# A transformer layer between two expert FFNs: causal masking moved to GpSimd, extra router products, projections respread, normalisation on ScalarE

## The chip, the cores and the metric

One core of a Trainium2 chip runs the whole program in one launch. The core has five engines with queues of their own: TensorE (PE in the profile, its weight loads PEld), VectorE (DVE), ScalarE (ACT), GpSimd (POOL) and SyncE (SP, which issues DMAs). The metric is device time in microseconds of one execution; the time before is the median of three runs, 1092.49 us (1091.41 to 1092.67).

## The reference

Input x has 32 sequences of 256 tokens of 128 values in float32. Each residual step normalises first, without learned scale.

```python
x = x + 0.5 * ffn(layernorm(x))
x = x + attn(layernorm(x))
x = x + 0.5 * ffn(layernorm(x))

def ffn(x):                # 4 groups of 2 experts, width 256
    macro = sigmoid(x @ macro_w)                      # best group of 4, its score normalised
    micro = sigmoid(einsum('td,gde->tge', x, micro_w))  # both experts of the group, normalised
    w = macro_top1[:, :, None] * micro_top2
    h = silu(einsum('td,edf->tef', x, gate_w)) * einsum('td,edf->tef', x, up_w)
    return einsum('te,tef,efd->td', w, h, down_w)

def attn(x):               # 16 heads of 8
    q, k, v = x @ Wq.T + bq, x @ Wk.T + bk, x @ Wv.T + bv
    blk = idx // 64 * 64
    masked = (qb >= kb) & (k_idx - q_idx - 2 * (kb - qb) >= 1)
    a = softmax(where(masked, -inf, q k^T * scale))
    return (a @ v) @ Wo.T + bo
```

In words, the mask lets a query see its own block of 64 keys up to itself, all of the later blocks and none of the earlier ones.

## The kernel before

The program runs in stages: router, sort and FFN; then the attention; then a second sort and FFN. Each engine has one function per stage, with all order written out by hand through semaphores.

The **router** (`router` on each engine) takes sixteen times four tiles of 128 tokens: TensorE transposes them (L1182), ScalarE copies the result to SBUF (L655), TensorE multiplies by 12 router columns (L1190), ScalarE copies the logits out (L658); VectorE takes statistics beside it. ScalarE also casts gate and up weights late in this loop (L662, L665), and GpSimd subtracts their high halves. The **sort** gives each token a place in slots of 128 tokens of one group, 68 slots; the **FFN** gathers a slot by indirect DMA, runs it through float32r products of 512 columns (L1229 to L1231), and scatters it. The sums go to `x1_dram` with mean and variance of each row.

The **attention** handles a sequence ("batch" b) at a time, two batches being a pair n; u is the place in the pair. For a pair, `norm_pair` (L1046, VectorE) normalises 4 tiles, `xn_transposes` and `project`/`project_v` (L1281 to L1297, TensorE) make q, k and v in PSUM bank A, which is used in a fixed order counted by `use_xnT`, `use_q` and so on; ScalarE evacuates each (L699 to L718). GpSimd splits q and k into three bfloat16 parts (`split`, L573: cast, subtract, cast, subtract) and spreads v (`place_v`, L584); SP writes the parts to DRAM and reads them back stacked by head.

For each batch, TensorE forms scores twice. `unit_max` (L1308) makes them query by key, two batches ahead, in 12 units over three PSUM banks; VectorE adds a mask and takes row maxima (L1065, `maxima`), then negates and splits them (`split_negmax`, L1070); they go back through TensorE (L1304) and a DMA as extra rows of the q stack. `unit_scores` (L1324) makes key by query scores with the maxima already subtracted, four groups of heads with three units each, over two banks. The first product of a unit adds the mask: identity times `mask_kq`, 256 columns (L1330) or 512 (L1338). ScalarE takes the exponential (L761, `exps`) and `weigh_values` (L1346, TensorE) multiplies by v, one group after the next group's scores; it waits for the exponentials (`st_free`). Group 3 of a batch is weighed at the start of the next iteration. Then come the copy of PV (L767), division, output projection, residual, statistics and second router for earlier batches.

All projections of pair n + 3 and v of pair n + 1 stand in the second batch (u = 1) of pair n:

```python
v=u == 1 and (not known(n) or n + 1 < PAIRS),
a=u == 1 and (not known(n) or n + 3 < PAIRS),
```

PE and DVE unroll their loop over batches; ACT, POOL and SP loop with `Fori` (`attention_loop`, L336).

Of the kernel before, what the change touches and what calls it, by code (L numbers as in the profile page):

```python
# [21 lines left out]
P = 128  # L22
# [36 lines left out]
def macaron(nc, x, wq, bq, wk, bk, wv, bv, wo, bo, attn_scale, macro_w, micro_w, gate_w, up_w, down_w, out,  # L59
            row_dram, x1_dram, part_dram):  # L60
    with ExitStack() as ctx:
# [15 lines left out]
        mask_kq = sb("mask_kq", [P, 4 * P], BF16)  # L77
# [24 lines left out]
        part_no = sb("part_no", [P, 1])  # L102
# [23 lines left out]
        ln1_rstd = sb("ln1_rstd", [P, NT])  # L126
        norm_space = sb("norm_space", [P, 2 * 1024])
# [88 lines left out]
        x1_in = [sem(f"x1_in{i}") for i in range(8)]  # L216
        ln1_done = sem("ln1_done")
# [16 lines left out]
        st_free = sem("probs_ready")  # L234
        pv_done = sem("pv_done")
# [45 lines left out]

        def first(n):
            return isinstance(n, int) and n == 0

        def use_xnT(n):
            return 4 * n if isinstance(n, int) and n < 3 else 6 * n - 4

        def use_q(n):
            return use_xnT(n) + 1

        def use_k(n):
            return use_xnT(n) + 2

        def last(n):
            return isinstance(n, int) and n == PAIRS - 1

        def use_v(n):
            if first(n):
                return 3
            return 6 * n + 4 if last(n) else 6 * n + 7  # L300

        def use_nm(n, u):
            if first(n):
                return (7, 11)[u]
            if isinstance(n, int) and n >= PAIRS - 2:
                return 6 * n + 6 + 2 * u - 3 * (n - PAIRS + 2)
            return 6 * n + 6 + 5 * u
# [13 lines left out]
        def stages(i, v):  # L321
# [8 lines left out]
                v=u == 1 and (not known(n) or n + 1 < PAIRS),  # L330
                vcopy=u == 0 and (not known(n) or 1 <= n < PAIRS),
                a=u == 1 and (not known(n) or n + 3 < PAIRS),
# [3 lines left out]
        def attention_loop(eng, iteration):  # L336

            for v in range(4):
                iteration(0, v)
            with eng.Fori(1, BATCH // 4 - 2) as i:  # L340
                for v in range(4):
                    iteration(i, v)
            for i in range(BATCH // 4 - 2, BATCH // 4):
                for v in range(4):
                    iteration(i, v)
            for v in range(2):
                iteration(BATCH // 4, v)
# [41 lines left out]
        def _(sp):  # L389
# [12 lines left out]
            def store_rows(r):  # L402
                sp.wait_ge(rt_rows, r + 1)
                table = row_dram[r].rearrange("(t p) c -> p t c" if r else "(p t) c -> p t c", p=P)
                for c in range(8):
                    sp.dma_start(table[:, 8 * c:8 * c + 8, :], rows[:, 8 * c:8 * c + 8, :]).then_inc(rows_out, 16)
# [35 lines left out]
            def attention():  # L442
                all_scattered(0)
                for c in range(8):
                    sp.dma_start(rows[:, 8 * c:8 * c + 8, 0:XROW],
                                 x1_tiles[:, 8 * c:8 * c + 8, :]).then_inc(x1_in[c], 16)
# [26 lines left out]
                attention_loop(sp, iteration)  # L473
# [8 lines left out]
        def _(pool):  # L482
# [19 lines left out]
            step(g.tensor_copy(part_no[:, :], pos_i[:, 0:1]))  # L502
# [11 lines left out]
            for m, sign, open_, shut in ((mask_qk, 1, (slice(0, BLK), slice(BLK, P)), (slice(BLK, P), slice(0, BLK))),  # L514
                                         (mask_kq, -1, (slice(BLK, P), slice(0, BLK)), (slice(0, BLK), slice(BLK, P)))):
                step(g.memset(m[:, :], 0.0))
                step(g.affine_select(out=m[:, 0:P], in_=m[:, 0:P], compare_op=ALU.is_ge, fill=BIG, base=0,
                                     pattern=[[-sign, P]], channel_multiplier=sign))
                step(g.memset(m[open_[0], open_[1]], 0.0))
                step(g.memset(m[shut[0], shut[1]], BIG))  # L520
            for k in range(1, 4):
                step(g.tensor_copy(mask_kq[:, k * P:(k + 1) * P], mask_kq[:, 0:P]))
# [26 lines left out]
            def ffn(r):  # L549
# [16 lines left out]
                pool.wait_ge(rows_out, 16 * 8 * (r + 1))  # L566
# [6 lines left out]
            def split(src, part, n, c, part_sem):  # L573

                c -= 6
                g.tensor_copy(part[:, 0, :], src[:, :]).then_inc(split_step, 1)  # L576
                pool.wait_ge(split_step, 6 * n + c + 1)
                g.tensor_tensor(rest[:, :], src[:, :], part[:, 0, :], ALU.subtract).then_inc(split_step, 1)
                wait_apart(pool, split_step, 6 * n + c + 2)
                g.tensor_copy(part[:, 1, :], rest[:, :]).then_inc(split_step, 1)  # L580
                pool.wait_ge(split_step, 6 * n + c + 3)
                g.tensor_tensor(part[:, 2, :], rest[:, :], part[:, 1, :], ALU.subtract).then_inc(part_sem, 1)

            def place_v(n):  # L584

                wait_apart(pool, a_free, use_v(n) + 1)
                if not first(n):
                    wait_apart(pool, pv_done, 8 * n)
# [6 lines left out]
            def pair(n, out_before, r_before):  # L595
# [4 lines left out]
                if out_before is None:  # L600
                    return
                pool.wait_ge(part_out[r_before], out_before)
                wait_apart(pool, a_free, use_q(n) + 1)
                split(qf, q_part, n, 0, q_split)
                pool.wait_ge(q_split, n + 1)
                wait_apart(pool, a_free, use_k(n) + 1)
                split(kf, k_part, n, 3, k_split)
# [12 lines left out]
            def attention():  # L620
                constant_rows()
                pool.wait_ge(w_in, 16 * N_WEIGHTS)
                pair(0, None, 0)
                pair(1, 32, 0)
                place_v(0)
                pair(2, 32, 1)

                def iteration(i, v):
                    b, n, u, r, has = stages(i, v)
                    if has["vcopy"]:  # L630
                        place_v(n)
                    if has["a"]:
                        pair(n + 3, 32 * (i + 1 + 1), r)

                attention_loop(pool, iteration)
# [9 lines left out]
        def _(act):  # L645
# [21 lines left out]
            def sort(r):  # L667
# [3 lines left out]
                def numbers(i, w):  # L671
# [3 lines left out]
                    s_.mul(slot_num[:, mine, 0, :], slot_hot[:, mine, :], part_no[:, 0:1]).then_inc(inv_part, 1)  # L675
# [5 lines left out]
            def ffn(r):  # L681
# [15 lines left out]
                slots_in_order(body)  # L697

# [35 lines left out]
            def attention():  # L734
                act.wait_ge(bias_step, 1)
                evac_xnT(0, 0)
                evac_q(0)
                evac_k(0)
                evac_v(0)
                evac_xnT(1, 1)  # L740
                evac_q(1)
                evac_k(1)
                evac_negmax(0, 0)
                evac_xnT(2, 0)
                evac_q(2)
# [17 lines left out]
                def iteration(i, v):  # L763
                    b, n, u, r, has = stages(i, v)
                    if has["prev"]:
                        act.wait_ge(pv_done, 4 * b)
                        s_.copy(pv_s[:, :, :], PV[:, :].rearrange("p (a q) -> p a q", a=2)).then_inc(pv_out, 1)  # L767
                    if has["v"]:
                        evac_v(n + 1)
                    if has["main"]:  # L770
                        exps(b, 0)
                    if has["a"]:
                        evac_xnT(n + 3, 1 - r)
                    if has["main"]:
                        exps(b, 1)
                    if has["a"]:
                        evac_q(n + 3)
# [11 lines left out]
                    if has["a"]:  # L789
                        evac_k(n + 3)  # L790
# [6 lines left out]
                    if has["main"]:  # L797
# [3 lines left out]
                        exps(b, 3, (2,))  # L801

                attention_loop(act, iteration)
# [736 lines left out]
```

## Time and profile before

| | us |
|---|---|
| median of three runs | 1092.49 |
| the profiled execution | 1092.43 |
| its span, first to last instruction | 1090.7 |
| router | 0 to 46.5 |
| sort, first FFN | 46.5 to 92, 92 to 294 |
| attention, set-up and loop | 294 to 359, 359 to 835 |
| sort, second FFN | 835 to 886, 886 to 1090.7 |

Over the span PE is busy 86%, DVE 73%, ACT 48%, POOL 44%; by engine the chain that ended last is 66% PE and 25% DVE. These shares are averages over stages with different limits. Starts and lengths in the rows below are microseconds from the span's start. A group that lies on the chain of waits is what the end was waiting for at that moment; matmuls are pipelined, so a piece of the chain can be shorter than the instruction.

### The profile page before, as it was taken

What the parts mean: (1) busy time and instruction counts of PE and PEld (TensorE: products, weight loads), DVE (VectorE), ACT (ScalarE), POOL (GpSimd) and SP (SyncE); (2) the same over time, 40 slices, a digit from 0 to 9 for tenths busy, and PEclk for the clock granted to TensorE, in tenths of its full rate; (3) what the DMA queues carried; (4) which work ended last, traced back from release to release, by engine and by line L of the source; (5) the groups of instructions that cost most, each with busy time, mean ns of one, the idle gap of its engine ahead of it and who ended that gap; (6) DMA issues with size and microseconds to landing.
All of it is one profiled execution on the core that took longest, in us unless ns stands there. A gap on an engine that the chain in (4) does not pass through costs nothing.

```text
span 1090.7 us, 26829 instructions
## 1 busy us (share of the span) xinstructions
PE 937.3 (86%) x8158; PEld 734.4 (67%) x8222; DVE 801.2 (73%) x3881; ACT 522.3 (48%) x1089; POOL 475.8 (44%) x557
## 2 busy tenths in 40 slices
PE   7726999999646899999999999999995269999996
PEld 7614888888612666666666676766663148888885
DVE  7295777777446889888888988888854966666663
ACT  2322444444210466666666666666663234444442
POOL 2434777777643033233332223332000357767773
PEclk9999999999955799999999999999998569999998
DMA  9030111111173333433333343333300611111110
GB/s 282 1 159 23 47 46 48 47 48 47 50 200 115 98 112 102 118 105 101 95 102 116 119 118 113 105 104 109 89 4 1 159 25 48 47 43 51 47 45 18
DMA packets 70236, 90.19 MB, mean 83 GB/s; under 512 B 9148, under 2 KB 59972, under 8 KB 65120
## 3 DMA queue, kind: packets, MB, share of 16 engines
q1 hardware_dynamic: 61408, 71.46, 22.2%
q0 software_dynamic: 8704, 17.13, 5.9%
q8 instruction: 72, 1.18, 0.5%
q14 instruction: 52, 0.43, 0.1%
HBM read 58.88 MB, written 30.22 MB: 82 GB/s over the span
## 4 chain that ended last, share of the span: by engine, by line
PE 66%; DVE 25%; issue 4%; DMA 2%; ACT 1%; SPq 0%; POOL 0%; DVEq 0%; POOLq 0%; ACTq 0%
DVE bank L1065 13%; PE bank L1267 11%; PE bank L1229 6%; PE bank L1231 6%; PE bank L1230 6%; PE bank L1240 5%; PE bank L1358 4%; PE bank L1315 3%; DVE maxs L1065 3%; PE bank L1290 3%; PE bank L1334 2%; PE bank L1190 2%; DVE prob L943 2%; PE bank L1341 2%; PE bank L1361 2%
## 5 line engine op out<-in xcount | busy, mean ns | idle before, releaser
L1065 DVE CUSTOM_DVE_ANT_0 bank<-bank,mask_qk 128x256 f32<-128x256 f32 (+1 forms) x1024 | 329.7, 389 | 74.9 <-PE bank L1315 53.1
L761 ACT ACTIVATE prob<-bank 128x512 f32<-128x512 f32 x384 | 223.3, 598 | 66.9 <-PE bank L1334 49.8
L554 POOL DMA_INDIRECT prob<-token_rows,ids x136 | 138.9, 1021 | 49.0 <-issue 38.3
L689 ACT ACTIVATE ffn_space<-bank 128x512 f32<-128x512 f32 x136 | 81.6, 600 | 160.6 <-PE bank L1231 160.6
L1031 DVE SCALAR_TENSOR_TENSOR ffn_space<-ffn_space,prob,bank 128x256 f32<-128x256 f32 x272 | 117.7, 474 | 38.8 <-ACT ffn_space L689 29.8
L1267 PE MATMUL bank<-down_s,ffn_space 128*128 x1088 | 144.2, 275 | 1.0 <-DVE norm_space L1038 0.9
L1065 DVE DVE_READ_ACCUMULATOR2_ANT maxs<- 128x1 f32 x1024 | 142.3, 139 | 0.0
L1267 PEld LDWEIGHTS bank<-down_s,ffn_space 128*128 128x128 f32 x1088 | 132.2, 192 | 1.9 <-issue 1.7
L695 ACT COPY ffn_space<-bank 128x256 f32<-128x256 f32 x272 | 88.0, 375 | 73.3 <-PE bank L1240 73.3
L1315 PE MATMUL bank<-k_stack,q_stack 72*128 72x256 bf16 x512 | 98.1, 285 | 9.3 <-DMA k_stack<-qk_parts 6.5
L1334 PE MATMUL bank<-q_stack,k_stack 74*128 74x256 bf16 x512 | 99.3, 275 | 0.0
L561 POOL DMA_INDIRECT x<-norm_space,ids x68 | 68.9, 1014 | 46.1 <-DVE norm_space L1002 24.7
L561 POOL DMA_INDIRECT out<-norm_space,ids x68 | 68.9, 1013 | 42.0 <-issue 28.3
L576 POOL CAST ffn_space<-ffn_space 128x512 bf16<-128x512 f32 x30 | 18.3, 610 | 153.1 <-ACT ffn_space L706 150.3
L1038 DVE TENSOR_TENSOR norm_space<-prob,bank 128x128 f32<-128x128 f32 x136 | 39.2, 288 | 61.8 <-PE bank L1267 61.5
L598 POOL TENSOR_TENSOR rows<-rows,bo_s 128x512 f32 (+1 forms) x16 | 20.4, 1276 | 145.0 <-DVE norm_space L1052 134.8
L1240 PE MATMUL bank<-ident,ffn_space 128*128 128x128 f32 x544 | 81.6, 273 | 0.0
L1358 PE MATMUL bank<-prob,v_aug 128*32 128x256 f32 x1024 | 81.5, 390 | 0.0
L1240 PEld LDWEIGHTS bank<-ident,ffn_space 128*128 128x128 f32 x544 | 67.8, 141 | 17.9 <-issue 0.2
L1330 PE MATMUL bank<-mask_kq,identb 128*128 128x256 bf16 x256 | 71.1, 278 | 0.0
L979 DVE TENSOR_SCALAR norm_space<-prob 128x128 f32<-128x128 f32 x136 | 46.7, 344 | 29.3 <-DMA prob<-token_rows,ids 28.8
L1229 PE MATMUL bank<-gate_hi,snT_hi 128*128 x136 | 65.5, 482 | 1.1 <-DVE snT_lo L991 0.7
(187 smaller groups left out, 1952.4 us busy)
## 6 DMA issues: line engine op xcount, KB each, us to landing
q_stack<-qk_parts SPq DMA_DIRECT2D x96, 192.0 KB
k_stack<-qk_parts SPq DMA_DIRECT2D x96, 192.0 KB
qk_parts<-ffn_space SPq DMA_DIRECT2D x32, 384.0 KB, 5.9
token_rows<-rows SPq DMA_DIRECT2D x16, 528.0 KB, 6.0
rows<-x SPq DMA_DIRECT2D x8, 520.0 KB, 7.2
rows<-in_x SPq DMA_DIRECT2D x8, 512.0 KB, 7.1
prob<-token_rows,ids POOLq DMA_INDIRECT x136, 2.6
x<-norm_space,ids POOLq DMA_INDIRECT x68, 2.3
```

What stands on the lines that cost most here:

```text
L554: g.indirect_dma_start(slot_rows[:, u, :], None, row_dram[r][:, :], bass.IndirectOffsetOnAxis(ap=ids[:, s:s + 1], axis=0), bounds_check=TO ...
L561: g.indirect_dma_start(FFN_DST[r][:, :], bass.IndirectOffsetOnAxis(ap=ids[:, s:s + 1], axis=0), slot_out[:, u, 0:FFN_COLS[r]], None, bound ...
L695: s_.copy(hidT[:, 1 - w, cols], HT[1 - w][:, cols]).then_inc(f_hTs, 1)
L761: s_.activation(dst, src[:, :], ACT.Exp).then_inc(st_free, 1)
L1031: ins = v_.scalar_tensor_tensor(hid[:, w, h], silu[:, w, h], slot_rows[:, u, W0 + e:W0 + e + 1], UP[w][:, h], ALU.mult, ALU.mult)
L1065: ins = v_.tensor_tensor_reduce(src[:, j * keys:(j + 1) * keys], src[:, j * keys:(j + 1) * keys], mask_qk[:, 0:keys], 1.0, LEAST, ALU.add, ...
L1229: t_.matmul(dst[:, :], snT_hi[:, w, :], hi[:, col], start=True, stop=False)
L1240: ins = t_.transpose(HT[1 - w][:, c * P:(c + 1) * P], hid[:, 1 - w, c * P:(c + 1) * P], ident[:, :])
L1267: ins = t_.matmul(Y[:, 0:C], hidT[:, w, c * P:(c + 1) * P], down_s[:, bass.ds(two_before + c * P, P)], start=(c == 0), stop=(c == FCH - 1))
L1315: ins = t_.matmul(dst[:, j * SEQ:(j + 1) * SEQ], q_stack[r][0:KMAX, u, h, 0:P], k_stack[r][0:KMAX, u, h, :], start=True, stop=True)
L1334: ins = t_.matmul(both[:, j, :], k_stack[r][0:KROWS, u, h, P:SEQ], q_stack[r][0:KROWS, u, h, :], start=False, stop=(j == 1), skip_group_ch ...
L1358: t_.matmul(dst[:, 0:SEQ], v_aug[:, 2 * u + 1, h, :], prob1[:, h % 8, :], start=(k == 0), stop=False, skip_group_check=True)
```

## The change

The score masks leave TensorE. GpSimd sets the masked probabilities to zero after the exponential, with two affine selects for each group of four heads, and `weigh_values` waits for that (`masked`). So that one triangle serves the whole tile of two blocks, the two blocks of 64 tokens in each tile are stored swapped while the attention runs: rows are loaded and stored in halves. v, xn and q of later pairs are made in the first batch of a pair, k in the second, and bank A's order is now a list. GpSimd's split is cut in halves and threaded between the masks. The normalisation of x is made by ScalarE as scale times x plus shift; VectorE makes scale and shift once. In the router, TensorE multiplies identities into a spare bank (`keep_busy`). All loops over batches are unrolled.

```diff
+            if n + 1 < PAIRS:
+                bank_a_order.append(("v", n + 1))
+            if n + 3 < PAIRS:
+                bank_a_order.append(("xnT", n + 3))
+            if n + 1 < PAIRS:
+                bank_a_order.append(("nm", n + 1, 0))
+            if n + 3 < PAIRS:
+                bank_a_order += [("q", n + 3), ("k", n + 3)]
+            if n + 1 < PAIRS:
+                bank_a_order.append(("nm", n + 1, 1))
...
+                v=u == 0 and n + 1 < PAIRS,
+                xq=u == 0 and n + 3 < PAIRS,
+                k=u == 1 and n + 3 < PAIRS,
...
+                    for here, there in halves(1):
+                        sp.dma_start(rows[here, 8 * c:8 * c + 8, 0:XROW],
+                                     x1_tiles[there, 8 * c:8 * c + 8, :]).then_inc(x1_in[c], 16)
...
+            def mask_probs(b, g4):
+
+                h = 4 * (g4 % 2)
+                pool.wait_ge(st_free, 12 * b + 3 * g4 + 2)
+                g.affine_select(out=prob1[:, h:h + 4, P:SEQ], in_=prob1[:, h:h + 4, P:SEQ], compare_op=ALU.is_ge,
+                                fill=0.0, base=0, pattern=[[0, 4], [1, P]], channel_multiplier=-1)
+                pool.wait_ge(st_free, 12 * b + 3 * g4 + 3)
+                g.affine_select(out=prob0[:, h:h + 4, :], in_=prob0[:, h:h + 4, :], compare_op=ALU.is_ge,
+                                fill=0.0, base=0, pattern=[[0, 4], [1, P]],
+                                channel_multiplier=-1).then_inc(masked, 1)
...
+                    if n >= 1:
+                        place_v(n)
+                    mask_probs(b, 0)
+                    mask_probs(b, 1)
+                    if ahead:
+                        add_bias(n + 3)
+                    mask_probs(b, 2)
+                    mask_probs(b, 3)
+                    if ahead:
+                        q_high(n + 3)
+                    mask_probs(b + 1, 0)
+                    if ahead:
+                        q_low(n + 3)
+                    mask_probs(b + 1, 1)
+                    if ahead:
+                        k_high(n + 3)
+                    mask_probs(b + 1, 2)
+                    if ahead:
+                        k_low(n + 3)
+                    mask_probs(b + 1, 3)
...
+            def norm_pair(n):
+
+                if n > 0:
+                    act.wait_ge(a_full, use_xnT(n - 1) + 1)
+                for k in range(4):
+                    t = 4 * n + k
+                    ins = s_.activation(xn[:, 0, k, :], tile(rows, t, 0, C), ACT.Identity,
+                                        bias=ln1_shift[:, t:t + 1], scale=ln1_rstd[:, t:t + 1])
+                ins.then_inc(ln1_done, 1)
...
+                def keep_busy(count):
+                    for _ in range(count):
+                        t_.matmul(spare[:, :].rearrange("p (k c) -> p k c", k=4), identb[:, :],
+                                  identb[:, :].unsqueeze(1).to_broadcast([P, 4, P]), start=True, stop=True)
+
                 pe.wait_ge(ident_ready, 1)
+                keep_busy(8)
...
                         ins.then_inc(r_xnT, 1)
+                    keep_busy(1)
...
                         ins.then_inc(r_log, 1)
+                        keep_busy(1)
...
-                    t_.matmul(both[:, :, P:SEQ], identb[:, :], mask_kq[:, 0:2 * P].rearrange("p (h q) -> p h q", h=2),
-                              start=True, stop=False, skip_group_check=True)
...
-                    t_.matmul(dst[:, :], identb[:, :], mask_kq[:, :], start=True, stop=False, skip_group_check=True)
...
-                pe.wait_ge(st_free, 12 * b + 3 * g + 3)
+                pe.wait_ge(masked, 4 * b + g + 1)
...
                         if g == 1:
...
+                            if has["v"]:
+                                project_v(n + 1, 1 - r)
+                            if has["k"]:
+                                project(wk_s, use_k(n + 3), 1 - r)
                         if g == 2:
+                            if has["xq"]:
+                                xn_transposes(n + 3)
...
                         if g == 3:
...
                             if has["prev"]:
                                 project_out(b)
+                            if has["xq"]:
+                                project(wq_s, use_q(n + 3), 1 - r)
```

ScalarE's queue follows: `evac_v` and `evac_k` stand after the exponentials of group 1, `evac_xnT` before those of group 3, `evac_q` and then `norm_pair(n + 4)` at the end of the iteration.

## Rows read from the trace of the kernel before

**Rows 1.** Busy time (and instructions) of each engine by stretch, granted clock, DMA share, GB/s:
```profile
...
core 0: us, PE busy (x) PEld busy (x) DVE busy (x) ACT busy (x) POOL busy (x), PEclk, DMA share, GB/s
0.00:46.50 46.50, 40.36 (x194) 39.90 (x194) 19.58 (x141) 17.38 (x36) 15.19 (x43) 1.00 0.55 166
...
359.00:371.00 12.00, 11.74 (x73) 8.09 (x76) 8.90 (x53) 6.05 (x10) 0.00 (x0) 0.52 0.45 130
465.50:495.32 29.82, 28.55 (x330) 20.56 (x333) 25.79 (x164) 19.65 (x38) 9.34 (x13) 1.00 0.37 109
...
```

**Rows 2.** Chain that ended last, in the router: start us, us, what:
```profile
...
14.58 0.94 PE bank L1182 x4
15.52 1.51 PE bank L1190 x8
...
41.70 1.90 ACT up_hi L665
...
```

**Rows 3.** The same chain in one pair of batches of the attention loop:
```profile
...
465.50 1.09 PE bank L1295 x8
...
466.81 0.11 PE bank L1330
...
469.12 0.44 PE bank L1374 x4
...
470.66 0.31 PE bank L1338
...
472.20 1.05 PE bank L1290 x2
...
475.46 0.91 PE bank L1290 x2
...
477.81 0.35 PE bank L1401 x4
...
480.15 0.57 PE bank L1358 x8
...
480.94 0.43 PE bank L1358 x8
481.37 0.22 PE bank L1361 x8
...
```

**Rows 4.** VectorE in that pair, in order: start us, us, instruction [idle before]:
```profile
...
481.96 0.30 DVE L1065 CUSTOM_DVE_ANT_0 bank<-bank,mask_qk 128x128 f32<-128x128 f32 x1 [0.16 <-PE bank L1320]
...
492.03 1.11 DVE L1052 TENSOR_SCALAR norm_space<-rows,ln_rstd 128x128 f32<-128x128 f32 x4
493.26 0.43 DVE L1065 CUSTOM_DVE_ANT_0 bank<-bank,mask_qk 128x256 f32<-128x256 f32 x1
...
496.67 0.30 DVE L1065 CUSTOM_DVE_ANT_0 bank<-bank,mask_qk 128x128 f32<-128x128 f32 x1 [1.15 <-PE bank L1320]
...
```

**Rows 5.** ScalarE in that pair, in order: start us, us, instruction [idle before]:
```profile
...
473.30 0.78 ACT L706 ACTIVATE ffn_space<-bank,bqs_s,scale_s 128x512 f32<-128x512 f32 x1 [1.47 <-PE bank L1290]
...
476.90 0.69 ACT L712 ACTIVATE ffn_space<-bank,bk_s 128x512 f32<-128x512 f32 x1
...
495.39 0.59 ACT L767 COPY pv_s<-bank 128x512 f32<-128x512 f32 x1 [1.75 <-PE bank L1361]
...
```

**Rows 6.** Groups on GpSimd by line and shape: xcount | busy us, mean ns | idle:
```profile
...
L578 POOL TENSOR_TENSOR ffn_space<-ffn_space 128x512 f32<-128x512 f32 x30 | 34.7, 1156 | 2.4
...
L576 POOL CAST ffn_space<-ffn_space 128x512 bf16<-128x512 f32 x30 | 18.3, 610 | 153.1 <-ACT ffn_space L706 150.3 <-POOL ffn_space L582 2.4
...
L598 POOL TENSOR_TENSOR rows<-rows,bo_s 128x512 f32 x10 | 12.8, 1280 | 102.0 <-DVE norm_space L1052 91.9 <-DMA qk_parts<-ffn_space 10.2
...
L517 POOL TENSOR_SCALAR_AFFINE_SELECT mask_qk<-mask_qk 128x128 f32<-128x128 f32 x1 | 0.3, 293 | 0.1
...
```

**Rows 7.** TensorE in order, attention set-up (first row) and start of the second FFN:
```profile
...
317.17 2.07 PE L1290 MATMUL bank<-norm_space,wq_s 128*128 128x512 f32 x2 [0.68 <-ACT norm_space L701]
...
886.64 0.79 PE L1229 MATMUL bank<-gate_hi,snT_hi 128*128 x1 [0.44 <-issue]
...
888.94 0.61 PE L1231 MATMUL bank<-up_hi,snT_lo 128*128 x1
...
889.41 0.48 PE L1229 MATMUL bank<-gate_hi,snT_hi 128*128 x1
...
```

More of the change, by code:

```diff
@@ L329, in stages, with attention_loop @@
                 prev2=not known(b) or b >= 2,
-                v=u == 1 and (not known(n) or n + 1 < PAIRS),
-                vcopy=u == 0 and (not known(n) or 1 <= n < PAIRS),
-                a=u == 1 and (not known(n) or n + 3 < PAIRS),
+                v=u == 0 and n + 1 < PAIRS,
+                xq=u == 0 and n + 3 < PAIRS,
+                k=u == 1 and n + 3 < PAIRS,
                 write=u == 0 and (not known(n) or n + 2 < PAIRS),
             )
[L336 to L347, printed above, removed]
+        def attention_loop(iteration):
+            for b in range(BATCH + 2):
+                iteration(b // 4, b % 4)
         def slots_in_order(body):
@@ L405, in store_rows @@
                 for c in range(8):
-                    sp.dma_start(table[:, 8 * c:8 * c + 8, :], rows[:, 8 * c:8 * c + 8, :]).then_inc(rows_out, 16)
+                    for here, there in halves(r):
+                        sp.dma_start(table[there, 8 * c:8 * c + 8, :],
+                                     rows[here, 8 * c:8 * c + 8, :]).then_inc(rows_out, 16)
             def all_scattered(r):
@@ L622, in attention @@
                 pool.wait_ge(w_in, 16 * N_WEIGHTS)
-                pair(0, None, 0)
-                pair(1, 32, 0)
-                place_v(0)
[L626 to L630, printed above, removed]
-                        place_v(n)
-                    if has["a"]:
-                        pair(n + 3, 32 * (i + 1 + 1), r)
-                attention_loop(pool, iteration)
+                add_bias(0)
+                add_bias(1)
+                q_high(1)
+                q_low(1)
+                k_high(1)
+                k_low(1)
+                place_v(0)
+                add_bias(2)
+                q_high(2)
+                q_low(2)
+                k_high(2)
+                k_low(2)
+                for n in range(PAIRS):
+                    b = 2 * n
+                    ahead = n + 3 < PAIRS
+                    if n >= 1:
+                        place_v(n)
+                    mask_probs(b, 0)
[16 more added lines that the diff above has]
+                    mask_probs(b + 1, 3)
             sort(0)
@@ L1153, in iteration @@
                         split_negmax(b + 2)
-                for b in range(BATCH + 2):
-                    iteration(b // 4, b % 4)
+                attention_loop(iteration)
             router()
```

169 lines of the change are left out of this document (78 added, 91 removed).

## The prediction

> **What bounds the kernel now.** I read the busy times by stage first, then the chain of waits, then each engine's order of time in one pair. The profiled execution took 1092.43 us, its span 1090.7, the median of the three timed runs is 1092.49; the sum is made against 1092.4 us, with 1.7 us around the span. The sorts and FFNs keep their instructions, so it is made in the router and the attention [rows 1].
>
> In the router the chain is TensorE alone: four tiles cost 0.94 us of transposes and 1.51 us of eight narrow products, 2.45 us, sixteen times [rows 2]. The granted clock is printed as 1.00 there [rows 1], but in the attention four such transposes take 0.44 us and four such products 0.35, so 0.70 for eight [rows 3]. The factor is two: I take the engine to be at 1.2 GHz throughout the router, whatever the print says.
>
> In the attention's loop a pair of batches takes 29.82 us [rows 1], and its halves have different limits. From 465.50 to 481.59 us the chain stays on TensorE: this batch carries all projections of the pair (v 1.09 us, transposes of xn 0.44, q 1.05, k 0.91) [rows 3]. From 481.96 us it runs on VectorE, which searches the row maxima two batches ahead: 10.07 us from the third unit until the maxima are negated and the normalisation begins, 1.23 until the first unit of the next batch, 3.41 until the third, which waits behind 1.09 us of v products; 14.71 in all [rows 4]. GpSimd is busy for 9.34 of 29.82 us [rows 1].
>
> **The change part by part.**
>
> *The score masks leave TensorE.* A batch drops eight products of 256 columns (0.11 us of chain each) and four of 512 (0.31): 2.1 us, 4.2 a pair [rows 3]. The batch that TensorE bounds falls from 16.1 to 14.0 us before anything is moved, below VectorE's 14.7; so most of the 4.2 us cannot come back. VectorE is late next.
>
> *The projections are spread.* The first batch of a pair gets v, xn and q (2.58 us), the second k (0.91). Without masks and projections a batch has 16.1 − 2.1 − 3.5 = 10.5 us of TensorE work, with its share 13.1 and 11.4; both lie under VectorE's cycle. In that cycle two things change. A 512-column mask product stands between the negated maxima and the first unit; I take 0.23 us off (bounds 0.11 and 0.31, the two pieces of [rows 3]): 1.23 becomes 1.00. Between first and third unit stand q in the first batch and nothing in the second: 3.41 − 1.09 + 1.05 = 3.37, and 2.32. The cycles are 10.07 + 1.00 + 3.37 = 14.44 us and 13.39 us. ScalarE now moves v and xn between exponentials of the first batch; I add 0.15 us for a score bank that comes free late (bounds 0 and 0.59, one such move [rows 5]): 14.6.
>
> *The triangle on GpSimd.* Sixteen affine selects of 128x512 a pair are added, and value weighing waits for them instead of for the exponentials. The trace has the select at 128x128 alone, 0.293 us. At 128x512 a cast takes 0.610 and the dearest instruction, the bias add, 1.280; four selects of 128 would be 1.17 [rows 6]. I take 0.62, as the select, like the cast, reads one tensor; the ends are 0.293 and 1.28. The total is 9.34 + 16 × 0.62 = 19.3 us a pair, no bound by itself.
>
> The queue is another matter: GpSimd runs in order, and the split of q and k is now threaded between the masks. In the batch from 465.50 us the first weighing was over, and q began, at 472.20 [rows 3]: 6.7 us, or 5.2 without v and xn (VectorE sets the pace, so I leave the masks in). In the new second batch k follows (0.91) and its evacuation (0.69 [rows 5]); the split of k can begin at about 7.0. Behind it queue half of that split (0.61 + 1.16 [rows 6] and gaps, 1.9), the masks of group 2 (1.3), the other half (1.95) and the masks of group 3 (1.3): ready at 13.5. Weighing of group 3 is wanted at 13.39 − 0.65 = 12.74, its pieces being 0.43 and 0.22 [rows 3]. So it waits 0.8 us; behind it in TensorE's queue is the third maxima unit, and VectorE waits for that. The second batch becomes 14.2 us. In the first, nothing is split ahead of the last mask, and q's 1.05 us gives time; I charge nothing.
>
> By the Trainium skill, GPSIMD Engine Reference, section 3.1 (Elementwise — side-by-side cycle accounting), a loop on this engine does 1.8 cycles per element at best, 769 ns for 512 elements. This trace's cast, at 0.610 us [rows 6], is below that. With 0.77 us a select the wait would be 1.4 us and the sum 7 us higher.
>
> A full pair becomes 14.6 + 14.2 = 28.8 us, 1.0 less; twelve of them run at full clock: −12 us. Pairs 13 and 14 have no xn, q or k: before, VectorE bounds both batches, 14.71 + 13.62 = 28.3; after, two of 13.4: −1.5 each, −3 us. The loop's first 12 us run at half clock [rows 1], where TensorE bounds; the masks gone save some 1.7 us. The last two batches search no maxima and alternate between TensorE and ScalarE: −1 us each (0 to 2.1), while the last weighing waits for two selects, +1.3: −0.7. Loop: −17.4 us.
>
> *The normalisation on ScalarE.* On VectorE its 1.11 us end at 493.14, before the first unit comes at 493.26 [rows 4], so taking it off frees nothing there. On ScalarE an instruction of 128 columns lies between a quarter of the q evacuation, which also reads scale and bias (0.20), and the whole of it (0.78 [rows 5]); I take 0.4, so 1.6 us for four, in the 1.75 us in which ScalarE waits for the last weighing [rows 5]. With 0.78 the cover falls 1.4 us short, a pair. In the set-up four of them replace 1.11 us on the path, with a small VectorE operation and a handover: +0.6 us. The halved row loads move the same bytes with twice the issues; I charge nothing, at worst one issue ahead of the first tiles.
>
> *The broad router products.* Eight stand ahead of the first transposes, then two in every four tiles. At half clock a wide FFN product takes 0.43 us (six from 886.64 to 889.2 us [rows 7]); I take that and 0.22 at full clock. If the clock rises early, four tiles cost 0.44 + 0.70 + 0.44 = 1.58 us in place of 2.45: sixteen times −0.87 is −14 us. I return 2, because the weight cast on ScalarE (1.90 us on the chain [rows 2]) is hidden less at the shorter period: −12 us. If the clock stays down, 32 products add 14 us, and the eight up to 0.5 more. What did the clock follow? In the second FFN it had risen 2.8 us after the first wide product. In the set-up q products of 2.07 us with gaps around them left it down [rows 7]. Eight broad products at half clock last 3.4 us without a gap, longer than the 2.8. I take the raised clock, at two in three.
>
> **Sum.** 1092.4 − 17.4 + 0.6 − 12 = 1063.6, so 1063 us.
>
> **Rivals.** *The router's clock does not rise*, the change not doing there what it says: 1063 + 12 + 14 = 1089 us, ± 8 from the attention. For it: the router keeps TensorE busy for 40 of 46.5 us [rows 1] and stays at half speed.
>
> *GpSimd's queue replaces TensorE's masks as the bound*, at the last value weighing of a pair's second batch. Four selects lie on that chain, so 0.1 us on a select costs 0.4 us a pair, 4.9 in twelve; the forecast's 29 us are gone at 0.62 + 0.6 = 1.22 us a select. At the bias add's 1.28 it ends at 1063 + 32 = 1095 us, slower. Against it: the select reads one tensor, the add two.
>
> *The attention stays at half clock.* The removed masks were wide products, and even with them the loop's first 12 us had 0.52 [rows 1]. A batch at half clock needs 26.2 or 22.8 us of TensorE work against 14.6 and 14.2, some 10 us more; from the third such batch the kernel is slower, and with four it is 1103 us.
>
> *The masks come in time*, GpSimd finishing early enough for 13.4 us in the second batch: 12 × 0.8 is another −10, 1053 us.
>
> **How the numbers follow.** Forecast 0.48, own range 1055 to 1075; router clock 0.27; GpSimd 0.10; half clock 0.07; masks in time 0.08. A measurement of this kernel tells about 0.2% (2.2 us) from no change. Faster: 0.48 + 0.08 + 0.14 of the router case (which straddles the bound) + 0.02 of the GpSimd case = 0.72; same 0.05 + 0.02 + 0.01 = 0.08; slower the rest, 0.20. The range, 1046 to 1096, takes in the masks in time, most of the router case and GpSimd up to 1.28 us.
>
> **What would show it.** Router: four transposes in 0.44 us and the logits scaled near 34 us, or 0.94 and near 60. Loop: a pair of 28.8 us, the second batch's last weighing released by GpSimd 0.8 us late, VectorE idle only ahead of first and third units. Affine selects near 0.62 us. ScalarE's 1.75 us ahead of the PV copy filled by the normalisation. The prediction is wrong if the selects slow VectorE, if the reads of the stacks come late in a shorter pair, or if another wait than GpSimd's ends last.

## The result, and the profile after

The changed kernel takes 1066.86 us (median of four runs, 1065.96 to 1068.63), 0.976 of the time before (1092.58 us in four runs beside it; 95% interval 0.9746 to 0.9782); 1063 was predicted. Its profiled execution took 1067.43 us with a span of 1065.6, so 25.1 us of span went. Cut at the same events in both traces:

| stretch | before, us | after, us | difference |
|---|---|---|---|
| start to the scaling of the first logits | 46.37 | 35.58 | −10.8 |
| first sort, to the first 512-column product | 48.77 | 50.55 | +1.8 |
| first FFN, to the first row load of the attention | 200.65 | 200.19 | −0.5 |
| set-up, to the first split of negated maxima | 43.99 | 46.58 | +2.6 |
| loop, to the last such split | 463.86 | 444.72 | −19.1 |
| rest of the loop, to the second logits | 36.14 | 35.12 | −1.0 |
| second sort | 46.86 | 46.88 | 0.0 |
| second FFN | 204.06 | 205.98 | +1.9 |

Busy time by stretch of the changed kernel (columns as in [rows 1]): its router, the first 12 us of its loop, and one pair of batches, from split of the maxima to split of the maxima.

```profile
0.00:35.60 35.60, 32.38 (x235) 27.36 (x235) 19.48 (x141) 17.08 (x36) 11.18 (x34) 1.00 0.72 217
352.40:364.40 12.00, 12.00 (x85) 9.12 (x84) 8.81 (x55) 7.16 (x12) 3.96 (x6) 0.55 0.51 149
451.56:480.11 28.55, 26.28 (x311) 17.86 (x308) 25.01 (x158) 20.25 (x43) 18.99 (x29) 1.00 0.38 111
```

Beside [rows 1], TensorE lost 2.3 us of work a pair, GpSimd gained 9.65, and the pair fell from 29.82 to 28.55 us. The router's chain, start us, us, what:

```profile
14.79 0.44 PE bank L1246 x4
15.44 0.79 PE bank L1255 x8
...
31.73 1.90 ACT up_hi L713
```

Four transposes at 0.44 us instead of 0.94 and eight products at 0.79 instead of 1.51 [rows 2]: the higher of the two clock levels, though the granted clock is printed as 1.00 in both. The weight cast still stands on the chain of waits. The chain in one pair of the loop:

```profile
460.94 1.07 PE bank L1356 x2
462.03 0.70 ACT ffn_space L770
...
462.85 0.62 POOL ffn_space L579
...
465.30 0.59 POOL prob L613
465.89 0.57 POOL ffn_space L586
...
466.53 1.16 POOL ffn_space L588
...
468.28 0.60 POOL prob L613
468.92 0.64 PE bank L1418 x8
...
470.14 0.30 DVE bank L1127
...
473.93 0.40 PE bank L1386 x4
...
475.11 1.10 PE bank L1361 x8
...
476.72 0.61 ACT prob L825
```

Where [rows 3, 4] had TensorE and then VectorE, the second batch now runs from k's projection (L1356) over ScalarE into GpSimd: split, masks of group 2, split, masks of group 3, then the last weighing (L1418). In the first batch it leaves VectorE at 473.93 us for TensorE and ScalarE. VectorE in the same pair:

```profile
465.96 0.53 DVE L1137 SCALAR_TENSOR_TENSOR negmax_p<-maxs,negmax_p 128x32 bf16<-128x32 f32 x1
467.42 0.43 DVE L1127 CUSTOM_DVE_ANT_0 bank<-bank,mask_qk 128x256 f32<-128x256 f32 x1 [0.93 <-PE bank L1381]
470.14 0.30 DVE L1127 CUSTOM_DVE_ANT_0 bank<-bank,mask_qk 128x128 f32<-128x128 f32 x1 [0.45 <-PE bank L1386]
...
480.11 0.19 DVE L1137 SCALAR_TENSOR_TENSOR negmax_p<-maxs,negmax_p 128x32 bf16<-128x32 f32 x1
...
484.52 0.30 DVE L1127 CUSTOM_DVE_ANT_0 bank<-bank,mask_qk 128x128 f32<-128x128 f32 x1 [1.02 <-PE bank L1386]
```

VectorE's waits are the ones ahead of first and third units, as forecast; the bracket names what ended each. New in the pair is that one of the two splits of the maxima (L1137) takes 0.53 us instead of 0.19. ScalarE's normalisation, and the selects on GpSimd's list of groups:

```profile
467.69 1.63 ACT L753 ACTIVATE norm_space<-rows,ln_shift,ln_rstd 128x128 f32<-128x128 f32 x4
469.84 0.59 ACT L831 COPY pv_s<-bank 128x512 f32<-128x512 f32 x1 [0.52 <-PE bank L1421]
```
```profile
L610 POOL TENSOR_SCALAR_AFFINE_SELECT prob<-prob 128x512 f32<-128x512 f32 x128 | 81.5, 637 | 120.6 <-ACT prob L825 120.6
```

### The profile page after: what moved, and what is told of

Same layout as the page of the kernel before. It is cut to its first block, busy times and chain, and to the rows that moved or that the text cites. A ratio compares the mean times of both kernels' runs of the same rounds, so it can differ in the third digit from the quotient of the medians.

```text
span 1065.6 us, 25859 instructions
## 1 busy us (share of the span) xinstructions
PE 894.2 (84%) x7879; PEld 680.6 (64%) x7879; DVE 785.4 (74%) x3819; ACT 534.3 (50%) x1153; POOL 630.8 (59%) x806
## 3 DMA queue, kind: packets, MB, share of 16 engines
q8 instruction: 69, 1.13, 0.5%
## 4 chain that ended last, share of the span: by engine, by line
PE 58%; DVE 21%; POOL 8%; issue 5%; ACT 3%; DMA 3%; SPq 0%; DVEq 0%; POOLq 0%; ACTq 0%
DVE bank L1127 11%; PE bank L1333 11%; PE bank L1297 6%; PE bank L1295 6%; PE bank L1296 6%; PE bank L1306 5%; PE bank L1418 5%; PE bank L1356 3%; DVE maxs L1127 3%; PE bank L1386 2%; DVE prob L1008 2%; PE bank L1421 2%; POOL prob L613 2%; POOL prob L610 2%; PE bank L1290 1%
## 5 line engine op out<-in xcount | busy, mean ns | idle before, releaser
L825 ACT ACTIVATE prob<-bank 128x512 f32<-128x512 f32 x384 | 218.1, 600 | 32.0 <-PE bank L1397 29.8
L610 POOL TENSOR_SCALAR_AFFINE_SELECT prob<-prob 128x512 f32<-128x512 f32 x128 | 81.5, 637 | 120.6 <-ACT prob L825 120.6
L613 POOL TENSOR_SCALAR_AFFINE_SELECT prob<-prob 128x512 f32<-128x512 f32 x128 | 81.5, 637 | 3.4 <-ACT prob L825 2.3
L1418 PE MATMUL bank<-prob,v_aug 128*32 128x256 f32 x1024 | 81.8, 391 | 1.5 <-POOL prob L613 0.4
L1381 PEld LDWEIGHTS bank<-k_stack,q_stack 72*128 72x128 bf16 x512 | 44.2, 99 | 33.9 <-DVE maxs L1127 19.0
```

The costliest lines, as they stand in the source:

```text
L610: g.affine_select(out=prob1[:, h:h + 4, P:SEQ], in_=prob1[:, h:h + 4, P:SEQ], compare_op=ALU.is_ge, fill=0.0, base=0, pattern=[[0, 4], [1, ...
L613: g.affine_select(out=prob0[:, h:h + 4, :], in_=prob0[:, h:h + 4, :], compare_op=ALU.is_ge, fill=0.0, base=0, pattern=[[0, 4], [1, P]], ch ...
L825: s_.activation(dst, src[:, :], ACT.Exp).then_inc(st_free, 1)
L1381: ins = t_.matmul(dst[:, j * SEQ:(j + 1) * SEQ], q_stack[r][0:KMAX, u, h, 0:P], k_stack[r][0:KMAX, u, h, :], start=True, stop=True)
L1418: t_.matmul(dst[:, 0:SEQ], v_aug[:, 2 * u + 1, h, :], prob1[:, h % 8, :], start=(k == 0), stop=False, skip_group_check=True)
```

## The experiments

Each quoted text is what was expected before the run: a theory, and one or more rivals. The pair lengths below are medians over the pairs at full clock, from split of the maxima to split of the maxima.

**The router without broad products.**

```diff
-                    for _ in range(count):
+                    for _ in range(0):
```

> The changed kernel without any of the broad products in the router, all else kept. Theory (the broad products alone brought the logits of the first router from 46.37 to 35.58 us, by holding TensorE at the faster clock level): a group of four tiles takes 2.45 us again, the scaling of the logits starts near 46 us, and since GpSimd has then ended its subtraction of weight halves (41 us in the changed kernel) the first sort gets back the 1.8 us it had lost: about 1066.9 + 10.8 - 1.8 = 1076 us. Rival (the router's gain is only passed on in part, since a later load or GpSimd's subtractions bound the start of the first FFN): 1067 to 1071 us.

Measured: 1078.86 us (1076.86 to 1080.34), ratio to before 0.988 (0.9856 to 0.9898), 12.0 us more than with them. Logits at 46.39 us; the first sort takes 48.60 us, 1.95 less than in the changed kernel, so the sort's loss comes with the early logits. The theory's 1076 is 3 us low. The two profiled spans differ by 10.2 us: 8.9 in router and first sort, 0.8 in the first FFN and 0.6 in the set-up, which this edit doesn't touch. What else the medians differ by stays open; the runs spread by 3.5 us.

**Only the eight ahead of the router, or only the two beside each group.**

> The changed kernel with the eight broad products ahead of the router, but none beside the groups of tiles. Theory (the ones beside the groups hold the clock, the eight only bring it up): the transposes start at full clock near 8 to 9 us and fall back within the next groups, groups then take 2.45 us, logits scaled near 44 to 46 us, about 1074 to 1076 us. Rival (once up, the clock stays with the router's own work): a group loses its two broad products, 2 x 0.22 us of its 1.66, logits scaled near 29 to 31 us, about 1061 to 1063 us.

> The changed kernel without the eight broad products ahead of the router, but with the two beside each group. Theory (the eight are what brings the clock up before the first tile; those beside the groups do it too, but later): a few groups at half clock with their broad products at 0.43 us each, some 2.45 + 0.86 = 3.3 us a group instead of 1.66, until the clock rises after 3 or so: +3 to +6 us, 1070 to 1073 us. Rival (without the eight it never rises in the router): 16 groups at 3.3 us, logits near 58 to 60 us, about 1088 to 1091 us. Second rival (the eight do nothing that the groups don't do at once): 1066 to 1068 us.

Only the eight: 1070.43 us, from runs at 1065.65, 1066.07, 1074.79 and 1079.55, ratio 0.983 (0.9783 to 0.9868). TensorE in order in its profiled run (1065.65 us): a group takes 1.28 us (19.02 to 20.30), less than with broad products, until without any pause its transposes go from 0.63 to 1.09 us and a group to 2.45:

```profile
19.02 0.63 PE L1246 MATMUL bank<-ident,rows 128*128 128x128 f32 x4
...
20.30 1.09 PE L1246 MATMUL bank<-ident,rows 128*128 128x128 f32 x4
```

Both answers held, one after the other, and in this run the sum came out by chance as in the changed kernel (logits at 35.06 us). Only those beside the groups: 1068.12 us (1066.99 to 1069.02), logits at 35.64: the second rival, within 0.1 us. The clock rises about a microsecond later than in the changed kernel, where a broad product goes from 0.63 us at 7.18 to 0.38 at 8.36:

```profile
8.06 0.63 PE L1233 MATMUL bank<-identb 128*128 128x512 bf16 x1
...
9.45 0.38 PE L1233 MATMUL bank<-identb 128*128 128x512 bf16 x1
```

So the broad products beside the groups both raise the clock and hold it; the eight ahead are not needed.

**What the first sort lost.** The kernel zeroes `up_lo` early and leaves out its subtractions.

```diff
+            step(g.memset(up_lo[:, :].bitcast(F32), 0.0))
...
+                if k == 1:
+                    pool.sem_inc(weights_lo, 1)
+                    break
```

> The changed kernel with GpSimd's four subtractions for the low halves of the up weights left out (those halves are zero instead, so this part of the FFN's product is missing; the products themselves still run). Theory (the first sort lost its 1.8 us because VectorE's operations ran beside these subtractions, 1.37, 1.10 and 1.13 us instead of 0.42, 0.59 and 0.29): these operations go back to the shorter times, and the time falls by 1.5 to 2 us, to about 1065 us. Rival (the sort's start is longer for another reason, such as its place in time): operations stay above 1 us and the time stays at 1066.5 to 1067.5 us.

Measured: 1064.89 us (1062.66 to 1071.32; a ratio of 0.976, 0.9737 to 0.9789, too wide to tell 2 us). The trace tells: the sort takes 47.18 us, 3.4 less. VectorE, first in the changed kernel with GpSimd's subtractions from its order of time, then in this run (its line numbers are four higher):

```profile
35.06 6.01 POOL L531 TENSOR_TENSOR up_lo<-ffn_space,up_hi 128x512 fp32r<-128x512 f32 x4
```
```profile
38.58 1.37 DVE L953 TENSOR_TENSOR prob<-prob,group_no 128x256 f32<-128x256 f32 x1
39.98 0.42 DVE L954 TENSOR_REDUCE r_min<-prob 128x64 f32<-128x256 f32 x1
...
41.56 1.13 DVE L957 CAST onehotb<-pv_s 128x256 bf16<-128x256 f32 x1
```
```profile
36.83 0.42 DVE L957 TENSOR_TENSOR prob<-prob,group_no 128x256 f32<-128x256 f32 x1
37.28 0.42 DVE L958 TENSOR_REDUCE r_min<-prob 128x64 f32<-128x256 f32 x1
...
38.37 0.29 DVE L961 CAST onehotb<-pv_s 128x256 bf16<-128x256 f32 x1
```

The two-tensor operation takes 1.37 us beside the subtractions and 0.42 without, the cast 1.13 and 0.29; the reduction takes 0.42 in both. The kernel before was not free of this: its subtractions of the up weights run from 43.76 to 49.40 us, over the first operations of the sort. Two of VectorE's operations took longer there, with 0.96 and 0.42 us in this run:

```profile
46.37 1.91 DVE L869 TENSOR_TENSOR logits<-logits,rows 128x768 f32<-128x768 f32 x1 [20.19 <-ACT logits L658]
48.77 0.92 DVE L886 TENSOR_TENSOR prob<-logits,r_max 128x256 f32<-128x256 f32 x1
```

That was 1.45 us; in the changed kernel five operations lose 3.40 between them. The difference is 1.95 us, and the sort lost 1.8; the 3.4 us is what leaving the subtractions out gives back. The Trainium skill, SBUF — State Buffer, Who interferes with whom, says that a VectorE instruction with two SBUF inputs contends with a GpSimd instruction that reads SBUF, that casts can too, that `tensor_reduce` doesn't on this chip, and that the loser waits for the whole instruction. These rows agree, and so does L1137 in the loop: it has two such inputs, and ends at 466.49 us (465.96 + 0.53), 0.03 after GpSimd's cast in the chain above (465.89 + 0.57).

**GpSimd's place in the second batch.**

```diff
-                    if ahead:
-                        k_low(n + 3)
                     mask_probs(b + 1, 3)
+                    if ahead:
+                        k_low(n + 3)
```

> The changed kernel with one move on GpSimd's queue: the low half of the k split (a cast and a subtraction, 1.8 us) goes behind the last affine selects of the second batch instead of ahead of them. Theory (the last weighing of the second batch waits for GpSimd, and VectorE's split of the negated maxima takes 0.53 instead of 0.19 us beside GpSimd's cast): the weighing comes 0.15 us earlier and the split is 0.34 us shorter, 0.3 to 0.5 us in each of 13 pairs, so 4 to 6 us: 1060 to 1063 us. Rival (neither ends last, TensorE and ScalarE do): within 1 us of 1066.9.

Measured: 1059.23 us (1057.52 to 1063.92), ratio 0.970 (0.9681 to 0.9726). The theory, with more than it asked: a pair of 27.92 us, 0.63 less. GpSimd and VectorE in it:

```profile
465.79 0.64 POOL L613 TENSOR_SCALAR_AFFINE_SELECT prob<-prob 128x512 f32<-128x512 f32 x1 [0.33 <-ACT prob L825]
466.37 0.61 POOL L586 CAST ffn_space<-ffn_space 128x512 bf16<-128x512 f32 x1
```
```profile
464.22 0.19 DVE L1137 SCALAR_TENSOR_TENSOR negmax_p<-maxs,negmax_p 128x32 bf16<-128x32 f32 x1
465.35 0.43 DVE L1127 CUSTOM_DVE_ANT_0 bank<-bank,mask_qk 128x256 f32<-128x256 f32 x1 [0.93 <-PE bank L1381]
467.78 0.30 DVE L1127 CUSTOM_DVE_ANT_0 bank<-bank,mask_qk 128x128 f32<-128x128 f32 x1 [0.16 <-PE bank L1386]
```

GpSimd now waits for ScalarE's exponentials instead of being waited for. L1137 gives back 0.34 us, and from first to third unit it takes 2.43 us instead of 2.72 (467.42 to 470.14): 0.29. Together they are the 0.63.

**Selects made twice in groups 2 and 3.**

```diff
+                if b % 2 == 1 and g4 >= 2:      # in the other run: == 0
+                    g.affine_select(...).then_inc(again, 1)
+                    pool.wait_ge(again, b // 2 * 2 + g4 - 1)
                 g.affine_select(out=prob0[:, h:h + 4, :], ...
```

> The changed kernel with the affine select of the earlier keys made twice in groups 2 and 3 of the second batch of a pair (the second one changes nothing): 0.64 us and a handover, some 0.75 us, for each. Theory (GpSimd's queue has no slack in the second batch): both come on top of each other at the last weighing, 1.3 to 1.5 us in each of 16 pairs: 1087 to 1091 us. Rival (GpSimd has a microsecond or more to spare there): 1067 to 1071 us.

> The same doubled affine select in groups 2 and 3 of the first batch of a pair, where GpSimd idles 2.12 and 1.63 us ahead of them in the changed kernel. Theory (idle GpSimd, and VectorE ends last in this batch, so a later select is taken up): 1067 to 1070 us. Rival (TensorE's queue stands at the weighing until the select is done, in this batch too, and the chain runs over TensorE and ScalarE): 0.7 to 1.4 us in each of 16 pairs, 1078 to 1089 us.

Second batch: 1120.06 us (1113.06 to 1126.98), far beyond the theory and slower than the kernel before (ratio 1.026). Two pairs take 30.02 us, 1.47 more than 28.55, as the theory has it; seven of thirteen take 33.1 to 33.7. In one of these TensorE waits 1.90 us, and then works at half clock. Below are its wait, the same wait in a pair without the fall, and the busy time by stretch (last the pair without the fall):

```profile
484.19 0.64 PE L1424 MATMUL bank<-prob,v_aug 128*32 128x256 f32 x8 [1.90 <-POOL prob L619]
...
581.14 0.64 PE L1424 MATMUL bank<-prob,v_aug 128*32 128x256 f32 x8 [1.89 <-POOL prob L619]
```
```profile
484.00:486.00 2.00, 1.81 (x24) 1.22 (x25) 0.59 (x5) 0.69 (x2) 0.92 (x5) 0.81 0.49 172
486.00:490.00 4.00, 4.00 (x25) 3.29 (x23) 3.97 (x32) 2.29 (x4) 1.49 (x3) 0.50 0.86 254
...
562.31:592.33 30.02, 26.30 (x311) 17.87 (x308) 24.67 (x159) 20.26 (x43) 20.30 (x31) 1.00 0.36 108
```

So the wait alone doesn't decide: thirteen pairs have it, at 1.89 or 1.90 us, and the granted clock falls to 0.50 behind nine of them and stays at 1.00 behind four. What tips it these runs do not show.

First batch: 1074.91 us (1071.89 to 1078.65). The full pairs take 28.68 us, only 0.13 more for two selects: GpSimd has room there. The 0.13 is VectorE's negation of the maxima, which now takes 0.31 instead of 0.18 us and ends 0.03 after a select (480.89 + 0.64):

```profile
481.25 0.31 DVE L1141 TENSOR_SCALAR negmax_p<-maxs 128x32 bf16<-128x32 f32 x1
```

The time lies between the two answers. The profiled execution was one of the two runs at 1071.9; of the 4.6 us that its span grew, 3.3 lie in the loop up to the last split and 1.35 in the batches behind it, where no maxima are searched. The two runs near 1078 us stay unexplained.

**The normalisation back on VectorE in the loop.**

```diff
+                    if u == 1 and n + 4 < PAIRS:
+                        norm_pair(n + 4)        # on VectorE, before the first unit
```

> The changed kernel with the normalisation of x in the loop back on VectorE (four operations, 1.11 us, ahead of the first maxima of the second batch), from the fifth pair on; ScalarE makes only the first four pairs. Theory (VectorE stands idle 0.93 us ahead of that first unit, so 1.11 us there are covered but for 0.2): 0 to 0.2 us in 12 pairs, 1066 to 1069.5 us. Rival (VectorE ends last through the second batch and has no cover): 1.1 us a pair, 1078 to 1081 us. Second rival (ScalarE's 1.63 us had delayed the next exponentials): 1063 to 1066 us.

Measured: 1067.17 us (1066.28 to 1074.98), ratio 0.978 (0.9758 to 0.9809); a pair of 28.55 us, unchanged. The wait ahead of the first unit covers the 1.11 us whole. In a full pair this part of the change is worth nothing. The profiled execution took 1071.25 us; some 2 us of what it took more lie in one batch near the loop's end, of 15.41 us instead of 13.52, in which the granted clock fell (0.57 from 753 to 756 us).

**The rows of x loaded whole.**

```diff
-                    for here, there in halves(1):
-                        sp.dma_start(rows[here, 8 * c:8 * c + 8, 0:XROW], ...
+                    sp.dma_start(rows[:, 8 * c:8 * c + 8, 0:XROW], ...
```

> The changed kernel, but with the rows of x for the attention loaded in whole chunks of 128 partitions again (8 issues) instead of in swapped halves (16); the tokens then lie in the other order under the affine selects, so the causal mask is not the wanted one. Theory (the set-up lost its 2.6 us mostly because the 16 issues take 16.67 us against 11.09 and the row load lands over the first write of the q and k parts, 5.30 us against 2.72): the write takes 2.7 to 3 us again and the first negated maxima come 2 to 2.6 us earlier, 1064 to 1065 us. Rival (ScalarE's normalisation, 1.66 us for four against 1.11 on VectorE, and its handover are what was lost): within 0.7 us of 1066.9.

Measured: 1064.94 us (1064.44 to 1065.55), ratio 0.974 (0.9715 to 0.9757). The set-up takes 44.73 us, 1.85 less than 46.58. The chain, changed kernel first:

```profile
294.55 1.66 ACT norm_space L753 x4
...
306.25 5.30 DMA qk_parts<-ffn_space
```
```profile
305.89 2.72 DMA qk_parts<-ffn_space
```

The write of the parts is back at 2.72 us. That is 2.58 us, of which the read of the stacks behind it takes 0.7 back. What stays of the set-up's 2.6 us is 0.74, about the normalisation's share.

**The masks back on TensorE**, projections spread as in the changed kernel.

```diff
-                pe.wait_ge(masked, 4 * b + g + 1)
+                pe.wait_ge(st_free, 12 * b + 3 * g + 3)
```

> The changed kernel with one part undone: the causal mask is a product on TensorE again, as in the kernel before (2.27 us of TensorE's busy time in a pair, 28.55 before against 26.28 after), and GpSimd makes no affine selects; the projections stay spread over both batches. Theory (the 1.28 us that a pair lost came from TensorE's mask products, and spreading the projections pays nothing without that): a pair of 29.6 to 30.2 us, 1084 to 1092 us. Rival (spreading the projections is what paid): 28.6 to 29.2 us a pair, since GpSimd's lateness of 0.63 us is then gone too, 1068 to 1077 us.

Measured: 1083.13 us (1082.42 to 1084.72), ratio 0.991 (0.9895 to 0.9927), a pair of 29.57 us: 1.02 of the pair's 1.28 us is lost again, 0.03 short of the theory's span (the time is 0.9 us short of it). It isn't all mask products: once a pair the negation ahead of L1137's counterpart takes 0.99 us instead of 0.20, beside GpSimd's last subtraction, which no selects push back here. It stands on the chain of waits. Without those 0.79 us the pair would take some 28.8 us (an estimate from these figures), within the rival's span. So the two parts were not separated, and how much each of them pays stays open.

```profile
470.75 0.99 DVE L1132 TENSOR_SCALAR negmax_p<-maxs 128x32 bf16<-128x32 f32 x1
```

**Two versions put together.** The first has five edits, the second three.

> The changed kernel with five edits: the low half of the k split last on GpSimd (measured alone: 0.63 us less in a pair); the rows of x loaded as one chunk and one rest, in halves (4 issues); the casts of the gate and up weights three groups earlier on ScalarE, and their low halves subtracted by VectorE in its idle 10 us ahead of the logits instead of by GpSimd; one broad product beside a group of tiles in the router instead of two. Theory (the terms add up): 7 us from the loop, 2 to 2.6 from the set-up, 3.4 from the first sort, 16 x 0.21 = 3.4 from the router: 1050 to 1053 us. Rival (with half the broad products the clock falls back within the router, as it did without any beside the groups): up to 8 us of this is lost, 1056 to 1062 us.

Measured: 1061.43 us (1058.49 to 1064.42): the rival. The loop's pair is 27.93 us and the first sort 47.17, as expected, but in the router TensorE waits 1.23 us for ScalarE behind the early cast, and some groups later the clock falls:

```profile
24.51 1.06 PE L1253 MATMUL bank<-wr_s,norm_space 128*128 128x12 f32 x8 [1.23 <-ACT norm_space L696]
...
31.51 1.72 PE L1253 MATMUL bank<-wr_s,norm_space 128*128 128x12 f32 x8
```

The logits come at 35.51 us, not near 32. Whether the wait or the missing broad products let the clock fall this run doesn't separate. The four row loads made the set-up longer, 49.73 us: fewer issues are not the remedy.

The second version, beside the moved split:

```diff
-                    if q == 12:                     # casts of gate and up on ScalarE
+                    if q == 10:
...
-                    if q == 14:
+                    if q == 12:
...
+                    dve.wait_ge(weights_hi, k + 1)  # the four subtractions of each, now on VectorE
```

> The changed kernel with the low half of the k split last on GpSimd's queue, the casts of the gate and up weights two groups earlier on ScalarE, and their low halves subtracted by VectorE behind its reciprocal square roots, ahead of the logits. Broad products and row loads are as in the changed kernel. Theory: the router's clock stays up (logits scaled at 35 to 36 us), the first sort takes 47.2 us instead of 50.55 from there to the first FFN product, and a pair takes 27.9 us: 1059.2 us of the moved k split alone, less 3.4, so 1055 to 1057 us. Rival (a cast that comes earlier makes TensorE pause and the clock falls in the router, as in the run with five edits): 1058 to 1062 us.

Measured: 1056.34 us (1054.11 to 1059.48), ratio 0.967 (0.9657 to 0.9688), below both kernels and as expected. Logits at 34.22 us, first sort 47.14, pair 27.92.

## Why the prediction was right, and where it was off

- **Router, −12: shown in the main.** It came to −10.8 in the trace. In the other runs with the same router the logits are scaled from 34.4 to 35.6 us, so most of the missing 1.2 is within what traces vary. That the medians with and without the products differ by just 12.0 is luck, since the first sort takes 1.95 back. The clock rose as taken, but not for the reason given: the eight uninterrupted products are not needed. The term "1.58 us" for a group was 1.68 (9.60 to 24.68 us for nine of them).
- **"The sorts and FFNs keep their instructions": failed.** They do, but the faster router brought more of the first sort over GpSimd's subtractions, and VectorE's two-tensor operations and cast waited for them: +1.8, a term that the sum put at nothing. The second FFN's +1.9 is not explained: in the runs above this stretch takes 204.6 to 206.1 us in kernels that do the same there. So 1.5 of it can be spread; but all of them lie above the one trace of the kernel before, 204.06.
- **Set-up, +0.6: the term for the row loads failed.** "I charge nothing" for the halves; their 16 issues take 16.67 us against 11.10, the load lands over the write of the parts, and that costs 1.85. The rest, 0.74, is the +0.6 for the normalisation.
- **A pair of 28.8: 28.55.** A select took 0.637 us (0.62 taken). In the Trainium skill, GPSIMD Engine Reference, section 3.1 (Elementwise — side-by-side cycle accounting), the prediction's 769 ns is the best case of a tight loop unrolled four times; the shortest loop bodies are given 1.03 cycles an element, 0.86 ns at that section's 1.2 GHz (an estimate). The select is nearer to these: from 128 columns (0.293 us) to 512 it grew by 0.90 ns a column. So 769 ns was no floor.
- **The last weighing waits for GpSimd: right in place, mis-sized.** Taking the wait away gave 0.63 us a pair where 0.8 was charged, and only 0.29 of it was the weighing's; 0.34 was VectorE blocked beside GpSimd's cast, a term the sum lacked.
- **"So most of the 4.2 us cannot come back. VectorE is late next": half right.** VectorE's cycle of the first batch was 14.38 us (14.6 taken), but the chain leaves it there for TensorE and ScalarE. The two are nearly tied: 0.13 us more of VectorE's negation made the pair 0.13 longer.
- **The normalisation frees nothing in the loop: shown.** A pair takes 28.55 us either way.
- **The loop, −17.4: mis-sized.** It came to −19.1 and −1.0. Twelve full pairs gave −15.5 where −12 was charged, since one lost 1.28 us and not 1.0. The start gave −1.0 (−1.7 charged), the last three batches with maxima −2.6 (−3 for pairs 13 and 14), the end −1.0 (−0.7).
- **The GpSimd rival had its mechanism right, and its price was perhaps too low.** Two selects more cost 1.47 us where the clock stayed, about as its slope has it, and some 3.4 us more (33.4 against 30.02) in most pairs, where the clock fell behind TensorE's wait. By these numbers a select as dear as the bias add would have cost more than the 32 us charged, unless the clock had held; no run shows one.
- **The masks in time**, the rival of −10 us, is in effect what the moved split makes: 13 pairs at 0.63, some 8 us, in an order that the change did not have.

Against the sum of 1063.6 the profiled 1067.4 us is 3.8 more: 2.0 in the set-up, 1.8 in the first sort, 1.9 in the second FFN, 1.2 in the router, less 2.7 in the loop and 0.5 in the first FFN; the last 0.1 lies around the span. So the nearness of the sum is in part luck: terms that were 6.9 us too low and 3.2 too high cancel.

## What to carry to other kernels

When a stage gets faster, look at what it now runs beside: instructions that are unchanged can still change their time. On a queue that runs in order, work that nobody awaits goes behind the work that somebody does; here one move of two instructions gave 0.6% of the kernel. A row load cut in halves moves the same bytes, and still has to be charged with its issues and with what it lands on.

## What the runs showed of the hardware beyond that

From the program's start on the granted clock is no measure: it is printed as 1.00 whether four transposes of the router take 0.94 or 0.44 us. After a fall it is: with the eight broad products alone, 20.30 to 34.00 us is printed as 0.50. In the loop the clock fell behind nine of thirteen waits of TensorE of 1.90 us, and the half-speed work behind such a wait cost more (3.4 us) than the wait. In the router it fell once with no pause before it, when the broad products beside the groups were left out. A GpSimd select, too, can hold up VectorE: a negation of 0.18 us took 0.31.
